# The attention result kept in feature order, its softmax scale applied in the projection

### What is the reference?

```python
qkv = (x @ w_qkv + b_qkv).reshape(b, n, 3, H, HD)     # x is normalised and modulated
scores = einsum('bhnd,bhmd->bhnm', q, k) * HD ** (-0.5)
attn = softmax(scores, axis=-1)
out = einsum('bhnm,bhmd->bhnd', attn, v).transpose(0, 2, 1, 3).reshape(b, n, d)
x = x + gate_a * (out @ w_proj + b_proj)
h = modulate(ln(x), shift_f, scale_f)
...  # MLP, second gated residual, rotation
```

### Which lines change?

The unscaled attention result and the row of sums go from `outT` to DRAM in feature order (`attnT`, `sums`), in two stores for each 512 columns. TensorE's transposes of it, the reciprocals, the multiplications and the token-ordered store are left out of the attention stage. The projection loads `attnT` as it is, and loads each head's sums broadcast over the head's feature rows (22 transfers a block). VectorE takes the reciprocal of the whole 128x5x512 tile of sums and multiplies the block by it; ScalarE and VectorE split from SBUF and not from PSUM, and the transposes of the loaded block are left out. The hardware loops of this stage become unrolled Python loops.

```diff
-OUT_AT = {1: 1, 6: 0}
...
-    if p in OUT_AT and n >= OUT_AT[p]:
-        items.append(("out", n - OUT_AT[p], OUT_AT[p]))
...
-            def store(n):
-                sp.wait_ge(ob_ready, (n + 1) * NQB)
-                dst = g["attn_scratch"][(n // H) * T:(n // H + 1) * T, (n % H) * HD:(n % H + 1) * HD].rearrange("(t p) d -> p t d", p=P)
-                sp.dma_start(dst, ob[n % 2][:, :, :]).then_inc(out_st[n % 2], 16)
+            def store(n, qb):
+                sp.wait_ge(oT_ready, n * NQB + qb + 1)
+                for x in range(2):
+                    cols = slice(qb * QB + x * 512, qb * QB + (x + 1) * 512)
+                    sp.dma_start(g["attnT"][n * HD:(n + 1) * HD, cols], oT[qb][x * VW:x * VW + HD, :]).then_inc(out_st[qb], 16)
+                    sp.dma_start(g["sums"][n:n + 1, cols], oT[qb][x * VW + HD:x * VW + HD + 1, :]).then_inc(out_st[qb], 16)
...
-                    store(n - 1)
+                    store(n - 1, 1)
...
+                store(n, 0)
...
 
                 act.wait_ge(av_done, n * SLOTS + (qb + 1) * KT)
+                if n:
+                    act.wait_ge(out_st[qb], 64 * n)
...
-            def out_half(n, qb, bk):
-                pe.wait_ge(oT_ready, n * NQB + qb + 1)
-                for t in range(4):
-                    last = pe.transpose(bk[:, t * P:(t + 1) * P], oT[qb][:, t * P:(t + 1) * P], ident[:, :])
-                last.then_inc(use_done, 1)
...
-            through_bank("out", NH - 1, 1)
...
-            def normalise(n, qb, bk):
-                ps = bk[:, :].rearrange("p (t x c) -> p x t c", x=2, c=VW)
-                dve.reciprocal(rc[:, :, :], ps[:, :, :, HD]).then_inc(rc_done, 1)
-                dve.wait_ge(rc_done, n * NQB + qb + 1)
-                if qb == 0 and n > 1:
-
-                    dve.wait_ge(out_st[n % 2], 16 * (n // 2))
-                o = ob[n % 2][:, qb * 8:(qb + 1) * 8, :].rearrange("p (x t) d -> p x t d", x=2)
-                for x in range(2):
-                    last = dve.tensor_tensor(o[:, x], ps[:, x, :, 0:HD],
-                                             rc[:, x, :].rearrange("p (t a) -> p t a", a=1).broadcast_to([P, 4, HD]), ALU.mult)
-                last.then_inc(ob_ready, 1)
-                dve.wait_ge(ob_ready, n * NQB + qb + 1)
-                dve.sem_inc(use_free, 1)
...
+def head_rows():
+
+    cuts = sorted(set(range(0, D, HD)) | set(range(0, D, P)) | {D})
+    once = [(f // P, f % P, f % P + e - f, f // HD) for f, e in zip(cuts, cuts[1:])]
+    return once + [(c, p0 + rows(c), p1 + rows(c), h) for c, p0, p1, h in once if c == KC - 1]
+
+
+HEAD_ROWS = head_rows()
+IN_PARTS = 3 + len(HEAD_ROWS)
...
-        oi = sb("attn_tok", [P, TPB, KC * P])
+        oi = sb("attnT_in", [P, KC, BLK])
...
+        rb = sb("sum_rows", [P, KC, BLK])
...
         def _(sp):
             def load_attention(it):
-                src = av[bass.ds(it, 1)].rearrange("a p t d -> p (a t) d")
-                sp.dma_start(oi[:, :, 0:D], src).then_inc(s["o_in"], 16)
-                sp.dma_start(oi[:, :, D:KC * P], src[:, :, full * P:D]).then_inc(s["o_in"], 16)
+
+                r0, cols = it // BPB * D, slice(it % BPB * BLK, it % BPB * BLK + BLK)
+                sp.dma_start(oi[:, 0:full, :], g["attnT"][r0:r0 + full * P, cols].rearrange("(c p) n -> p c n", p=P)).then_inc(s["o_in"], 16)
+                for p0 in (0, tail):
+                    sp.dma_start(oi[p0:p0 + tail, full, :], g["attnT"][r0 + full * P:r0 + D, cols]).then_inc(s["o_in"], 16)
+                for c, p0, p1, h in HEAD_ROWS:
+                    of = g["sums"][it // BPB * H + h:it // BPB * H + h + 1, cols]
+                    sp.dma_start(rb[p0:p1, c, :], bass.AP(tensor=of.tensor, offset=of.offset, ap=[[0, p1 - p0], [1, BLK]])
+                                 ).then_inc(s["o_in"], 16)
...
-                    s.wait(sp, "o_tr", it * KC + KC)
+                    s.wait(sp, "o_lo", it * KC + KC)
...
-            with sp.Fori(0, NBLK - 2) as i:
+            for i in range(NBLK - 2):
...
                         s.wait(act, "p_done", it * KC)
-                    s.wait(act, "o_tr", it * KC + c + 1)
-                    act.activation(oh[:, c, :], tp[c][:, :], ACT.Copy).then_inc(s["o_hi"], 1)
+                    s.wait(act, "o_norm", it * KC + c + 1)
+                    act.activation(oh[:, c, :], oi[:, c, :], ACT.Copy).then_inc(s["o_hi"], 1)
...
-            def attention_transposes(it):
-                s.wait(pe, "o_in", 32 * it + 32)
-                for c in range(KC):
-
-                    s.wait(pe, "xm_ready", (it - 2) * KC + c + 1)
-                    transposes(oi, c, P, "o_tr")
...
-            first_transposes(0)
...
                         last = pe.matmul(hp[m % HR][0:r, :], w, xx, start=(n == 0), stop=(n == len(passes) - 1))
                     last.then_inc(s["p_done"], 1)
-                if nxt:
-                    if prev:
-                        attention_transposes(it + 1)
-                    else:
-                        first_transposes(it + 1)
-
                 s.wait(pe, "p_ready", it * KC + KC)
                 for t in range(TPB):
-                    if nxt:
-                        s.wait(pe, "o_lo", it * KC + KC + t + 1)
-                    else:
+                    if prev:
                         s.wait(pe, "xm_ready", it * KC - KC + t + 1)
                     for c in range(full):
                         last = pe.transpose(tp[t][:, c * P:(c + 1) * P], pT[:, c, t * P:(t + 1) * P], ident[:, :])
                     last.then_inc(s["b_done"], 1)
-                if nxt:
-                    s.wait(pe, "o_lo", it * KC + 2 * KC)
-                else:
+                if prev:
                     s.wait(pe, "xm_ready", it * KC)
...
 
             iteration(0, False, True)
-            with pe.Fori(0, NBLK - 2) as i:
+            for i in range(NBLK - 2):
...
 
             def attention_lo(it):
+                s.wait(dve, "o_in", IN_PARTS * 16 * (it + 1))
+                dve.reciprocal(rb[:, :, :], rb[:, :, :]).then_inc(s["rb_done"], 1)
+                s.wait(dve, "rb_done", it + 1)
+                for c in range(KC):
+                    dve.tensor_tensor(oi[:, c, :], oi[:, c, :], rb[:, c, :], ALU.mult).then_inc(s["o_norm"], 1)
                 for c in range(KC):
                     r = rows(c)
                     s.wait(dve, "o_hi", it * KC + c + 1)
-                    dve.tensor_tensor(ol[0:r, c, :], tp[c][0:r, :], oh[0:r, c, :].bitcast(F32), ALU.subtract).then_inc(s["o_lo"], 1)
+                    dve.tensor_tensor(ol[0:r, c, :], oi[0:r, c, :], oh[0:r, c, :].bitcast(F32), ALU.subtract).then_inc(s["o_lo"], 1)
 
 
...
-            "attn_scratch": dram("attn_scratch", [B * T, D]),
+            "attnT": dram("attnT_scratch", [B * D, T]), "sums": dram("sums_scratch", [NH, T]),
```

More of the change, by code:

```diff
@@ L769, in attention @@
         oT = [sb(f"outT{i}", [P, 512]) for i in range(NQB)]
-        rc = sb("recip_sum", [P, 2, KT // NQB // 2])
-        ob = [sb(f"out_tok{u}", [P, KT, HD]) for u in range(2)]
         sc = [psum(f"scoresT{i}", [P, 512]) for i in range(SCORES)]
@@ L777, in attention @@
         ones_ready, sc_done, exp_done, av_done = (sem(x) for x in ("ones_ready", "sc_done", "exp_done", "av_done"))
-        use_done, use_free, nm_ready, nmT_ready, oT_ready, v_ready, ob_ready, rc_done, chain = (
-            sem(x) for x in ("use_done", "use_free", "nm_ready", "nmT_ready", "oT_ready", "v_ready", "ob_ready", "rc_done", "chain"))
-        out_st = [sem(f"out_st{u}") for u in range(2)]
+        use_done, use_free, nm_ready, nmT_ready, oT_ready, v_ready, chain = (
+            sem(x) for x in ("use_done", "use_free", "nm_ready", "nmT_ready", "oT_ready", "v_ready", "chain"))
+        out_st = [sem(f"out_st{u}") for u in range(NQB)]
         WS = sum(WIDTHS.values())
@@ L851, in _ @@
                     load_stacks(n + STACKS)
-            store(NH - 1)
-            for u in range(2):
-                sp.wait_ge(out_st[u], 16 * NH // 2)
+            store(NH - 1, 1)
+            for u in range(NQB):
+                sp.wait_ge(out_st[u], 64 * NH)
             sp.wait_ge(w_out, 96 * SPLITS)
@@ L993, in through_bank @@
                     max_row(h, bk)
-                elif kind == "out":
-                    out_half(h, x, bk)
                 else:
@@ L1138, in from_bank @@
                     row_copy(h, bk)
-                elif kind == "out":
-                    normalise(h, x, bk)
                 else:
@@ L1149, in _ @@
                         from_bank(*item)
-            from_bank("out", NH - 1, 1)
             dve.wait_ge(lu_chain, 5 * (RD + 1))
@@ L1213, in projection @@
         tp = [psum(f"trans_ps{i}", [P, BLK]) for i in range(KC)]
-        names = ("w1_in wp_in bias_in bias_ready o_in x_in o_tr o_hi o_lo p_done p_ready b_done x2_ready r_tr r_ready "
+        names = ("w1_in wp_in bias_in bias_ready o_in x_in o_norm o_hi o_lo rb_done p_done p_ready b_done x2_ready r_tr r_ready "
```

(5 more changed lines are left out.)

### What does the profiler show before the change?

One profiled execution on the slowest core, in us unless ns is written; L12 is line 12 of the kernel. 1 busy time (PEld: TensorE's weight loads), 2 busy tenths in 40 slices (PEclk: granted clock), 3 DMA queues, 4 the chain that ended last, 5 costly groups with the idle time before them and its releaser, 6 DMA issues. The chain is left out here.

```text
span 3979.4 us, 46537 instructions
## 1 busy us (share of the span) xinstructions
PE 3778.9 (95%) x16630; PEld 2398.8 (60%) x16630; DVE 2084.1 (52%) x4371; ACT 1428.7 (36%) x2612; POOL 116.2 (3%) x114
## 2 busy tenths in 40 slices
PE   5799989999999999999999999979969999999998
PEld 2677765555555555555555555537758878788775
DVE  4444438766766676667666766714632222222222
ACT  0121113555555555555555555544421111111111
POOL 0000000000000000000000000000000000000000
PEclk8899987999999999999999999999979999999998
DMA  5233231222112121221202211026564344343432
GB/s 170 87 119 103 91 121 33 65 54 55 40 47 65 45 65 35 52 63 46 65 22 65 59 50 43 26 79 228 211 208 122 120 128 130 120 124 121 125 108 78
DMA packets 237542, 356.69 MB, mean 90 GB/s; under 512 B 117923, under 2 KB 128163, under 8 KB 223686
## 3 DMA queue, kind: packets, MB, share of 16 engines
q1 hardware_dynamic: 237118, 354.57, 30.0%
q10 hardware_dynamic: 264, 0.05, 0.0%
HBM read 243.50 MB, written 109.89 MB: 89 GB/s over the span
## 5 line engine op out<-in xcount | busy, mean ns | idle before, releaser
L1092 DVE TENSOR_REDUCE max_parts<-shared 128x1 f32<-128x512 f32 x2048 | 1253.2, 682 | 563.7 <-PE shared L964 563.7
L898 ACT ACTIVATE probs<-scoresT 128x512 f32<-128x512 f32 x2048 | 1070.6, 610 | 769.5 <-PE scoresT L944 740.7
L956 PE MATMUL av<-probs,v_stat 128*64 128x512 f32 x4096 | 949.2, 600 | 0.0
L944 PE MATMUL scoresT<-q_stack,k_stack 110*128 110x512 f32 x2048 | 759.4, 422 | 2.4 <-ACT probs L898 2.3
L964 PE MATMUL shared<-k_stack,q_stack 108*128 108x512 f32 x2048 | 715.0, 412 | 2.2 <-DVE basis_step L1080 1.9
L944 PEld LDWEIGHTS scoresT<-q_stack,k_stack 110*128 110x128 f32 x2048 | 383.9, 188 | 455.6 <-issue 258.0
L956 PEld LDWEIGHTS av<-probs,v_stat 128*64 128x64 f32 x4096 | 265.6, 136 | 485.6 <-issue 401.4
L964 PEld LDWEIGHTS shared<-k_stack,q_stack 108*128 108x128 f32 x2048 | 396.7, 194 | 71.9 <-DVE max_parts L1092 24.1
L1789 DVE CAST hid_hi<-hid 128x512 fp32r<-128x512 f32 x144 | 62.9, 437 | 712.7 <-ACT hid L1633 712.7
L1758 PE MATMUL acc<-hid_hi,w_ring 128*128 128x512 f32 x1296 | 417.0, 393 | 10.5 <-DMA w_ring<-w_lo_scratch 10.4
L1633 ACT ACTIVATE hid<-hid_ps,b_fc 128x512 f32<-128x512 f32 x144 | 99.2, 689 | 837.8 <-PE hid_ps L1691 837.8
(11 more groups left out here) (251 smaller groups left out, 2798.0 us busy)
## 6 DMA issues: line engine op xcount, KB each, us to landing
w_ring<-w_hi_scratch SPq DMA_DIRECT2D x144, 288.0 KB, 2.6
w_ring<-w_lo_scratch SPq DMA_DIRECT2D x144, 256.0 KB, 3.3
q_stack<-q_hi_scratch SPq DMA_DIRECT2D x64, 288.0 KB
k_stack<-k_hi_scratch SPq DMA_DIRECT2D x64, 288.0 KB
x_blk<-in_x SPq DMA_DIRECT2D x9, 1152.0 KB, 6.8
w_part<-in_L_cond_w_fc SPq DMA_DIRECT2D x32, 324.0 KB, 4.3
w_hi_scratch<-w_part_hi SPq DMA_DIRECT2D x32, 324.0 KB, 5.1
w_lo_scratch<-w_part_lo SPq DMA_DIRECT2D x32, 324.0 KB, 5.1
```

The lines of the kernel that those rows point to most:

```text
L898: act.activation(pr[i % RING][:, x * 512:(x + 1) * 512], sc[(2 * i + x) % SCORES][:, :], ACT.Exp, scale=SCALE).then_inc(exp_done, 1)
L944: pe.matmul(sc[i % SCORES][:, :], k[u][0:STK + 2, m * P:(m + 1) * P], q[u][0:STK + 2, x * 512:(x + 1) * 512], start=True, stop=True).then_ ...
L956: last = pe.matmul(av[x * VW:(x + 1) * VW, :], vst[n % 2][:, m, :], pr[i % RING][:, x * 512:(x + 1) * 512], start=(m == 0), stop=(m == KT ...
L1092: dve.tensor_reduce(mxp[:, qt, kc:kc + 1], bk[:, :], op=ALU.max, axis=AX.X).then_inc(use_free, 1)
```

### What were the times without the change?

| What | Value |
|---|---|
| median of 3 runs | 3980.58 us |
| the profiled execution | 3981.16 us, span 3979.4 us, mean clock 0.972 |
| TensorE, VectorE, ScalarE busy over the span | 95%, 52%, 36% |
| 600 to 1600 us (attention) | TensorE busy 999.02, VectorE 710.38, ScalarE 523.41; clock 0.98 |
| 1600 to 2550 us (attention) | TensorE busy 950.00, VectorE 659.68, ScalarE 518.05; clock 1.00 |
| 2720 to 2760 us (projection) | TensorE busy 37.82, VectorE 21.92, ScalarE 18.94; clock 1.00 |
| 2800 to 2840 us (projection) | TensorE busy 37.82, VectorE 19.78, ScalarE 17.03; clock 0.98 |
| 2920 to 2960 us (into the MLP) | TensorE busy 8.74; clock 0.56 |
| residual additions, 4 of full width a block, 8 blocks | start from 2711.0 to 2908.5 us, so about 28 us a block |
| `attn_tok` loads, 1152 KB | 8.1 us from issue to landing (median) |

### What did the forecast say?

Predicted: TensorE bounds attention, and VectorE's serial order with the reciprocal sets the projection's period; -38 (attention) +154 (seven periods) +17 (first reciprocal) = +133, so 4113 us, range 4050 to 4180.

### What happened to the run time?

Slower: a run takes 3.4% more time than it did.

The kernel takes 4117.95 us, the median of 4 runs (4116.27 to 4127.45), against 3984.18 us before (now 4 runs, one more than in the table above, 3975.89 to 3989.65): a ratio of 1.0342, 95% interval 1.0327 to 1.0358. The profiled execution has a span of 4114.6 us against 3979.4 us, 135.2 us more, at a mean clock of 0.951 against 0.972.

A forecast was written before the change was run, and what follows sets the result against it.

The forecast's parts named there:

- The bound of the attention stage: Attention stage: TensorE is the bound, so dropping 256 transposes there takes about 38 us off the end.
- The reciprocal's rate: Projection, VectorE: the 128x2560 reciprocal runs at an estimated 6.5 ns an element, 17 us a block.
- The opposite case: Projection: a large reciprocal runs at about 1 ns an element, periods stay near 26 to 29 us, about 3945 us; faster 0.06.
- The period: Projection: VectorE's serial order with the reciprocal in it makes a period 50 us, 22 more than before.
- How often: Projection: the 22 us longer period is counted seven times, 154 us.
- The start of the stage: Start of the projection: the first block's reciprocal adds about 17 us.

### Why the forecast of 4113 us held, and which terms were off

The main cause: the softmax sums are now inverted after they are spread over the feature rows, 128x2560 elements for each block, on VectorE, in the serial order between two blocks. One such reciprocal took 16.15 us, and with it alone left out the kernel took 3997.69 us in place of 4117.95 us. Added alone to the kernel before, it gave 4081.72 us in place of about 3982 us.

- **The bound of the attention stage.** The prediction had TensorE as the bound and took 38 us off for the 256 transposes of the result. The direction held. The size was too large: from the first to the last scores the stage went from 2010.8 to 1981.7 us, 29.1 us less, and the tail behind it (from there to the first load of the projection, counted below with the start) is 3.1 us shorter. Part of the difference is that the busy time of a group of four transposes, 0.60 us, overlaps the next group. The trace of before shows it:

```profile
1502.66 0.60 PE L974 MATMUL shared<-ident,outT 128*128 128x128 f32 x4
1503.19 2.79 PE L956 MATMUL av<-probs,v_stat 128*64 128x512 f32 x12
```

From start to start it is 0.53 us, so by this one group an estimated 33 us for the 63 groups of the stage. The other 4 us stay open.

- **The reciprocal's rate.** It was read from instructions of 1, 4 and 8 elements (151, 178 and 198 ns) as 6.5 ns an element, hence 17 us. Measured at 128x2560 it is 16.15 us, and at 128x512 3.35 us, so 6.25 ns an element. A multiply of 128x512 takes 0.684 us, about 1.3 ns an element. The opposite case, that a large reciprocal runs at 1 ns an element and the kernel ends near 3945 us, did not occur. Its time was also too low for its own condition: with the wide reciprocal left out altogether the kernel took 3997.69 us, as a period is then 33.5 us and not the 26 to 29 us that the case assumed. The Trainium skill (VectorE: DVE Perf Modes, First, the fixed hardware budget) says that Reciprocal is an iterative divide with a repeat count of 8; the trace is in keeping with an operation of several steps, 6.25 ns an element, 4.7 times the multiply's, and for the size this measurement decides.

- **The period.** About 50 us was forecast against 28, as VectorE's serial order with the reciprocal in it. Measured: a mean of 49.9 against 28.2 us. The order held, and most sizes too: the reciprocal 16.15 us where 17 was forecast, the multiply 3.0 where 3.4, the transfers 2.8 where the forecast was rounded up by 2, all else 27.8 where 27.5. Set against a usual period of before, 27.9 us, 2.2 us go that VectorE waited and no longer does, and the reciprocal adds 16.1 and 0.2 of idle time, which gives the 41.9 us of the kernel before with a reciprocal added. The multiply adds 3.0, and the wait for the broadcast sums 2.8 (with these loaded for the first block alone each period was 2.9 us shorter). The other 2.3 us fit the lower clock of TensorE's first transposes: the wait for the standard deviation grows from 0.5 to 2.0 us and that for the modulated block from 7.25 to a mean of 8.1. That last part was read from the traces alone; no run shows it as a cause.

- **How often.** This step failed: seven periods were charged with 22 us each, 154 us. The last block prepares no next one, so its period has no reciprocal. Six periods are 21.7 us longer and the seventh is 0.3 us shorter (26.4 against 26.7 us), and the measured term is 129.9 us.

- **The start of the stage.** This step failed too, the other way: 17 us was put down for the first block's reciprocal. Measured from the last scores to the first addition it is 37.0 us more. Two reciprocals, not one, stand ahead of the first addition, for the blocks 0 and 1, 32.3 us, and two multiplies, 6.0 us. VectorE starts on the first 5.9 us later after the last scores than before, since it waits for the biases: the tail of attention is 3.1 us shorter, but SyncE needs 9.5 us to issue the first block's 22 broadcast loads, behind which the projection's weights and biases queue. Against this, the wait ahead of the second block is 13.7 us, for its sums, where it was 21.0 us, for the high part. With the wide reciprocals left out that wait grew to 22.6 us, so that only 23.6 of the 32.3 us came back.

The sum forecast was -38 +154 +17 = +133. By the two profiled executions it is -29 in attention, +130 over the periods, +37 from the last scores to the first addition, and -3 in all the rest: +135. The forecast was right in its mechanism, but that its total came within 3 us is luck: 24 us too much over the periods stood against 20 us too little at the start and 9 us too much taken off in attention.

### What carries over to other kernels?

Invert a softmax sum before it is spread, while it is one number a row and head: here 65,536 values in 128x512 took 3.35 us once, and spread over the features 129 us in 8 blocks. Done once, with the trip of the sums to VectorE and back to DRAM, the kernel took 4011.86 us in place of 4117.95 us. Ask of a new operation on an engine that is half idle whether it stands in the loop that this engine itself closes; there its full duration is added, however low the busy share. When a steady period is extrapolated, count apart the blocks at the start that are prepared early and the last that prepares nothing.

### What did the runs show that was not expected?

Issuing many small transfers costs the issuing engine's time. SyncE after the change, in one block (start us, duration us of the issues, how many):

```profile
2729.51 0.39 SPq L1225 DMA_DIRECT2D x_resid<-in_x  x1
2729.95 0.50 SPq L1216 DMA_DIRECT2D attnT_in<-attnT_scratch  x1
2730.49 1.20 SPq L1218 DMA_DIRECT2D attnT_in<-attnT_scratch  x2
2731.73 10.22 SPq L1221 DMA_DIRECT2D sum_rows<-sums_scratch  x22
2742.41 0.38 SPq L1229 DMA_DIRECT2D xs_hi_scratch<-x_modT_hi_c  x1
```

The 22 broadcast loads take 10.2 us to issue, 0.46 us each, and the reciprocal that waits for them starts at 2746.20 us, 4.3 us after the last. So 10.2 of the 14.5 us from the first broadcast load to the reciprocal pass while they are issued. The Trainium skill (DMA: Bandwidth & Descriptors, Issuing engines are not separate DMA queues) says that a sequencer's time to start a DMA is usually small relative to the DMA itself; for one of these loads the trace agrees, 0.46 us against 4.3 us, and it adds up for 22 in a row. No run separates this from the data's own time: the core's DMA engines were also busy in the same stretch, for all of 2731.7 to 2736 us (404 GB/s) and for 89% of 2736 to 2742 us.

Where TensorE's idle time stands decides which work runs at the low clock. The group of residual transposes after the change, and TensorE and its granted clock in three stretches around it:

```profile
2771.27 4.53 PE L1333 MATMUL trans_ps<-ident,x_resid 128*128 128x128 f32 x20 [24.74 <-DVE x_resid L1441]
```

```profile
2746.00:2771.00 25.00, 0.53 (x5) 0.29 (x3) 24.77 (x16) 2.98 (x5) 0.00 (x0) 0.56 0.19 71
2771.00:2775.00 4.00, 3.73 (x18) 3.66 (x19) 3.61 (x13) 2.08 (x4) 0.00 (x0) 0.50 0.00 0
2777.00:2785.00 8.00, 8.00 (x37) 6.61 (x36) 2.00 (x4) 1.56 (x2) 0.00 (x0) 1.00 0.96 340
```

The columns are the stretch, its length, the busy time of TensorE, its weight loads, VectorE, ScalarE and GpSimd, then clock, DMA share and GB/s. After 24.7 us of idle time the 20 residual transposes ran at the lower level, 1.2 GHz, and took 4.53 us; from 2777 us the matmuls behind them had 2.4 GHz again. The same group in the kernel before, and in the kernel before with a reciprocal:

```profile
2741.78 2.40 PE L1344 MATMUL trans_ps<-ident,x_resid 128*128 128x128 f32 x20 [2.07 <-DVE x_resid L1470]
```

```profile
2763.56 3.24 PE L1398 MATMUL trans_ps<-ident,projT 128*128 128x128 f32 x16 [14.11 <-DVE attnT_lo L1433]
...
2768.58 2.40 PE L1345 MATMUL trans_ps<-ident,x_resid 128*128 128x128 f32 x20 [1.34 <-DVE x_resid L1475]
```

There the 14.1 us of idle time ended ahead of the transposes of the projected block, and the residual transposes had full speed. The Trainium skill (TensorE: Matmul & The Clock Gate, What's actually happening) says that the gate gives an idle array 1.2 GHz and a busy one 2.4; these rows agree.
